# A graph kernel's third layer: its sums in two tables in place of four

**Profiler page.** One profiled execution on the slowest core, in us unless ns is written; L12 is line 12 of the kernel. 1 busy time (PEld: TensorE's weight loads), 2 busy tenths in 40 slices (PEclk: granted clock), 3 DMA queues, 4 the chain that ended last, 5 costly groups with the idle time before them and its releaser, 6 DMA issues. The chain is left out here.

```text
span 6563.1 us, 97234 instructions
## 1 busy us (share of the span) xinstructions
PE 4465.4 (68%) x17620; PEld 3407.7 (52%) x17621; DVE 4225.6 (64%) x10350; ACT 2825.5 (43%) x7829; POOL 4174.9 (64%) x3730
## 2 busy tenths in 40 slices
PE   7477766705565557755555555657788888888899
PEld 4344444403343335644444444436666676666688
DVE  4477777786666666744444444446788888888454
ACT  0144443453333332422222222223688888887443
POOL 0677777517777772288888888841777777776110
PEclk9677777856767778977777777779798888888899
DMA  6454544346666662277777777764766666665100
GB/s 205 125 131 131 132 131 130 93 136 202 203 200 202 200 200 71 71 104 105 104 104 104 105 103 104 104 154 172 211 190 192 187 184 191 187 192 153 39 31 29
DMA packets 644440, 920.30 MB, mean 140 GB/s; under 512 B 92783, under 2 KB 500943, under 8 KB 644272
## 3 DMA queue, kind: packets, MB, share of 16 engines
q0 software_dynamic: 277808, 587.53, 39.9%
q1 hardware_dynamic: 347024, 311.25, 16.6%
q10 hardware_dynamic: 19440, 19.79, 0.9%
HBM read 742.43 MB, written 175.77 MB: 140 GB/s over the span
## 5 line engine op out<-in xcount | busy, mean ns | idle before, releaser
L1667 POOL DMA_INDIRECT gcn<-c_update,c_target x832 | 1319.4, 1586 | 276.1 <-issue 222.8
L2043 POOL DMA_INDIRECT s_rows<-kv,s_idx x832 | 800.7, 962 | 399.7 <-issue 210.2
L1306 PE MATMUL psum<-g_rows,g_onehot 128*128 x1664 | 623.1, 538 | 599.3 <-ACT g_rows L1221 492.1
L662 POOL DMA_INDIRECT e_rows<-hrow,e_idx x832 | 817.4, 982 | 253.4 <-issue 237.3
L1198 POOL DMA_INDIRECT g_rows<-x,g_idx x784 | 786.4, 1003 | 249.7 <-issue 221.6
L1306 PEld LDWEIGHTS psum<-g_rows,g_onehot 128*128 128x128 f32 x1664 | 422.7, 268 | 799.7 <-issue 723.7
L1615 PE MATMUL psum<-c_same,c_onehot 128*128 128x128 f32 x1664 | 361.6, 385 | 646.1 <-DVEq L1593 645.9
L1615 PEld LDWEIGHTS psum<-c_same,c_onehot 128*128 128x128 f32 x1664 | 307.3, 276 | 750.6 <-DVEq L1593 434.0
L725 PE MATMUL psum<-e_rows,e_onehot 128*128 128x265 f32 x1664 | 602.8, 522 | 132.8 <-DVE acc L819 69.6
L1625 PE MATMUL psum<-support,c_mix 128*128 x1664 | 601.8, 528 | 0.0
L2098 ACT ACTIVATE s_rows<-s_rows 128x32 f32<-128x32 f32 x2496 | 549.3, 306 | 2.3
(11 more groups left out here) (358 smaller groups left out, 9176.0 us busy)
## 6 DMA issues: line engine op xcount, KB each, us to landing
g_attr<-in_edge_attr SPq DMA_DIRECT2D x196, 512.0 KB
c_srow<-rows_src SPq DMA_DIRECT2D x208, 256.0 KB
e_drow<-rows_dloc SPq DMA_DIRECT2D x208, 128.0 KB
s_drow<-rows_dloc SPq DMA_DIRECT2D x208, 128.0 KB
s_feat<-in_edge_feat SPq DMA_DIRECT2D x832, 32.0 KB
n_sums<-gcn SPq DMA_DIRECT2D x100, 256.0 KB
e_rows<-hrow,e_idx POOLq DMA_INDIRECT x832
gcn<-c_update,c_target POOLq DMA_INDIRECT x832
```

The lines of the kernel that those rows point to most:

```text
L662: pool.indirect_dma_start(rows[u][:, s, 0:D + H], None, k.hrow, bass.IndirectOffsetOnAxis(ap=idx[u][:, s:s + 1], axis=0)).then_inc(gathere ...
L1306: pe.matmul(k.psum[:, s, 0:D], onehot[q % 2][:, s, :], rows[:, bass.ds(m[q % 2 * GROUP + s], 1), :].rearrange("p o d -> p (o d)"), start=T ...
L1667: pool.indirect_dma_start(k.gcn[a], bass.IndirectOffsetOnAxis(ap=target[q][:, a:a + 1], axis=0), update[q][:, a, :], None, compute_op=ALU. ...
L2043: pool.indirect_dma_start(rows[at.u][:, st, 0:2 * D], None, k.kv, bass.IndirectOffsetOnAxis(ap=idx[at.u][:, st:st + 1], axis=0)).then_inc( ...
```

**Starting point.**

| what | before |
|---|---|
| time, median of 3 runs | 6556.53 us |
| the profiled execution's own time | 6564.97 us |
| its span in the profile | 6563.1 us |
| third layer's edge stage, first to last scatter | 2772.8 to 4345.2 us |
| GpSimd busy in 2772 to 4346 us | 1319.4 of 1574 us |
| mean share of the DMA engines there | 0.75 |

**Reference program.**

```python
def _L2_gnn_ref(x, edge_val, W, b, edge_row, edge_col):
    support = jnp.matmul(x, W)
    gathered = support[edge_col] * edge_val[:, None]
    out = jax.ops.segment_sum(gathered, edge_row, num_segments=x.shape[0])
    return out + b
...
x = _layernorm(x + _L2_gnn_ref(x, edge_weight, L2_gnn_W, L2_gnn_b, src, dst), axis=-1)
```

**Change tried.** Two tables are left. Steps 0 and 2 of a group add to table 0, steps 1 and 3 to table 1; a scatter still waits for all earlier ones to its table. The node stage loads two tables and makes one add. The zeros and their buffer are gone.

```diff
+TABLES = 2
-    k.gcn = [dram(f"gcn{a}", (NP, D)) for a in range(GROUP)]
+    k.gcn = [dram(f"gcn{a}", (NP, D)) for a in range(TABLES)]
...
-            pool.memset(zero[:], 0.0).then_inc(zeroed, 1)
...
-            act.wait_ge(zeroed, 1)
-            for table in k.gcn[2:]:
-                for half in table.rearrange("(h t p) d -> h p t d", h=2, p=P):
-                    act.dma_start(half, zero[:].unsqueeze(1).to_broadcast([P, NT // 2, D])).then_inc(table_out, 16)
...
                     for a in range(GROUP):
-                        wait_if_any(pool, scattered[a], g * 16)
+                        wait_if_any(pool, scattered[a % TABLES], g * 32 + a // TABLES * 16)
                         pool.sem_inc(passed, 1)
-                        pool.indirect_dma_start(k.gcn[a],
+                        pool.indirect_dma_start(k.gcn[a % TABLES],
                                                 bass.IndirectOffsetOnAxis(ap=target[q][:, a:a + 1], axis=0),
                                                 update[q][:, a, :], None, compute_op=ALU.add
-                                                ).then_inc(scattered[a], 16)
+                                                ).then_inc(scattered[a % TABLES], 16)
...
-                for a in range(GROUP):
+                for a in range(TABLES):
                     sp.dma_start(sums[b][:, a], pair(k.gcn[a], m)).then_inc(landed[b], 16)
...
-                both = lambda a: sums[b][:, a:a + 2].rearrange("p a t d -> p (a t d)")
-                ch.then(dve.tensor_tensor(both(0), both(0), both(2), ALU.add))
-                ch.then(dve.tensor_tensor(flat(y[b]), flat(y[b]), flat(sums[b][:, 1]), ALU.add))
+                for a in range(1, TABLES):
+                    ch.then(dve.tensor_tensor(flat(y[b]), flat(y[b]), flat(sums[b][:, a]), ALU.add))
```

More of the change, by code:

```diff
@@ L265, in prepare @@
         above = sb("p_above", [P, SEL_TILES, P])
-        zero = sb("p_zero", [P, D])
         bias_row = sb("p_bias", [P, D])
@@ L283, in prepare @@
         rows_stored, tables_stored = sem("p_rows_stored"), sem("p_tables_stored")
-        mask_ready, zeroed, table_out = sem("p_mask_ready"), sem("p_zeroed"), sem("p_table_out")
+        mask_ready, table_out = sem("p_mask_ready"), sem("p_table_out")
         bias_landed = sem("p_bias_landed")
@@ L1548, in gcn_edges @@
         srow_landed = [sem(f"c_srow_landed{q}") for q in range(RING)]
-        scattered = [sem(f"c_scattered{a}") for a in range(GROUP)]
+        scattered = [sem(f"c_scattered{a}") for a in range(TABLES)]
         setup, chain, passed = sem("c_setup"), sem("c_chain"), sem("c_passed")
@@ L1664, in _ @@
                     for a in range(GROUP):
-                        wait_if_any(pool, scattered[a], g * 16)
+                        wait_if_any(pool, scattered[a % TABLES], g * 32 + a // TABLES * 16)
                         pool.sem_inc(passed, 1)
-                        pool.indirect_dma_start(k.gcn[a],
+                        pool.indirect_dma_start(k.gcn[a % TABLES],
                                                 bass.IndirectOffsetOnAxis(ap=target[q][:, a:a + 1], axis=0),
                                                 update[q][:, a, :], None, compute_op=ALU.add
-                                                ).then_inc(scattered[a], 16)
-            for a in range(GROUP):
-                pool.wait_ge(scattered[a], 16 * PASSES * RING)
+                                                ).then_inc(scattered[a % TABLES], 16)
+            for a in range(TABLES):
+                pool.wait_ge(scattered[a], 16 * (STEPS // TABLES))
 def gcn_nodes(nc, k, gamma, beta, wq, wk, wv, bqkv):
@@ L1689, in gcn_nodes @@
         b_rows = sb("n3_b_rows", [P, 3, D])
-        sums = [sb(f"n3_sums{b}", [P, GROUP, 2, D]) for b in B]
+        sums = [sb(f"n3_sums{b}", [P, TABLES, 2, D]) for b in B]
         y = [sums[b][:, 0] for b in B]
@@ L1842, in add_sums @@
                 m = it * PAIRS + b
-                ch = Chain(dve, sum_chain, m * 5)
-                dve.wait_ge(landed[b], (it + 1) * (16 * GROUP))
-                both = lambda a: sums[b][:, a:a + 2].rearrange("p a t d -> p (a t d)")
-                ch.then(dve.tensor_tensor(both(0), both(0), both(2), ALU.add))
-                ch.then(dve.tensor_tensor(flat(y[b]), flat(y[b]), flat(sums[b][:, 1]), ALU.add))
+                ch = Chain(dve, sum_chain, m * 4)
+                dve.wait_ge(landed[b], (it + 1) * (16 * TABLES))
+                for a in range(1, TABLES):
+                    ch.then(dve.tensor_tensor(flat(y[b]), flat(y[b]), flat(sums[b][:, a]), ALU.add))
                 norm_stats(dve, ch, y[b], stats[b], mean_var[b], var_ready)
-                assert ch.n == 5
+                assert ch.n == 4
             def out_scale(it, b):
```

**Estimate beforehand.** GpSimd's scatter issue was taken to bound the third layer's edge stage, becoming bound by round trips with two tables. 6557 + 1250 added - 55 saved gave about 7750 us, range 7200 to 8180.

**Outcome.** The edit cost 6.8% of the run time.

The changed kernel takes 7004.44 us (median of 8 runs, 6996.94 to 7008.55), the kernel before 6557.59 us beside it: a ratio of 1.0678, 95% interval 1.0665 to 1.0691. It is 447 us slower. The profiled execution's spans are 6998.6 and 6563.1 us, 435.5 us apart.

A forecast was written before the change was run, and what follows sets the result against it.

The forecast's parts named there:

- The cause, which was foreseen: Third layer's edge stage: with two tables each scatter waits for the one two before, 2.2 us room; about 1250 us added.
- the landing time: Third layer's edge stage: a scatter lands near 5.0 us after its issue, giving 3.4 us a scatter.
- two bounds: Landing in the third layer's edge stage: 5.6 to 5.9 us from 81 waits, about 6.1 us from the stage's end.
- More in flight, longer to land: Third layer's edge stage: landing could shorten to 4.0 us with fewer scatters in flight, giving 2.9 us a scatter.
- The savings: Node stage: one add per pair and half the table loads gone, 30 to 60 us; zeros gone, 0 to 15 us.
- The other side: Edge stage: scatters land within 2.2 us, no wait appears, only savings stay, about 6500 us; chance of faster 0.05.

**Why the prediction was right in direction and far off in size.**

**The cause, which was foreseen.** In the third layer's edge stage GpSimd issues 832 scatters back to back, mostly one every 1.855 us (1.89 us on average). With four tables a scatter had 5.9 us between the end of an issue and the start of the scatter that waits for its landing, with two only 2.2 us. The main cause of the loss is that a scatter needs 3.1 to 3.6 us for this: the stage grew from 1572.4 to 2035.6 us, 463 us, as idle time of GpSimd before scatters (276.1 us before, 749.1 us after; the issues themselves took 9 us less). Four tables with nothing changed but the wait, two scatters back, took 7014.4 us and spent 2034.6 us in the same stage, while the rest of the change alone (no zeros, two tables loaded and one add in the node stage, but the scatters of before) took 6548.7 us beside 6559.4 us before. So it is the wait, not the tables.

**The step that failed: the landing time.** The prediction let a scatter land 5.0 us after its issue, a guess below two bounds of 5.6 to 6.1 us. By its sum two scatters take one issue, one landing and 0.2 us to start, 1.55 + 5.0 + 0.2 = 6.75 us, so 3.4 us a scatter and 1250 us added. Measured, landing and start together are 3.0 to 3.1 us with one scatter in flight (four tables, each scatter waiting for the one before it) and a mean of 3.06 and 3.63 us for the two waits of a group of four scatters with two in flight. A pair of scatters then takes 1.55 + 3.34 = 4.89 us, 2.45 us a scatter, 0.557 us more than before ((9.79 - 7.56) / 4, from the 9.79 and 7.56 us that a group took); 832 times that is the 463 us. The form of the sum held; the landing put into it was about 1.9 us too long.

**Where the two bounds went wrong.** First, 81 scatters of the kernel before had a landing named as what came last before them, and the prediction read this as landings of 5.6 to 5.9 us. But their idle time was the usual 0.30 us. With four tables and each scatter waiting for the one three before it in place of four, so with 4.0 us in place of 5.9 us, the kernel lost 43 us, not the 440 us that such landings would cost. A releaser's name without any idle time beyond the usual does not time the landing. Second, the prediction took the stage's end, 7.8 us from the last issue to the next stage's first instruction, less 1.7 us that another end of stage had cost, as landing. The DMA engines had gone quiet 1.9 us after the last issue. And the stretch does not follow the landing: in all five kernels with four tables it took 7.7 to 7.8 us, whether one, two, three or four scatters were in flight, and in the two with two tables 5.8 and 6.0 us. It goes with the number of tables, each of which GpSimd waits for at the end of the stage, about 1 us a table; why wasn't followed further.

**More in flight, longer to land.** The prediction allowed for a landing that shortens as fewer scatters are in flight, down to 4.0 us, and that was still too long. With one in flight the next scatter started 3.06 us after the issue on average, no sooner than for the shorter of the two waits with two in flight (3.06 us too). At the end of the stage, where the trace of the kernel before shows them singly, the bursts of data lie one behind the other with hardly any overlap, so there, with no load beside them, no queue was seen that could empty. What does lengthen a landing is another transfer beside it: with the 256 KB load that each group of four scatters needs made twice, the kernel with two tables took 7207.7 us, 203 us more. By this a part of the 463 us is the first load's: the longer of the two waits exceeds the other by 0.57 us a group, an estimate of 119 us.

**The savings.** Predicted were 30 to 60 us in the node stage and 0 to 15 us at the start, 55 us in the sum. The rest of the change alone saved 10.6 us. VectorE's add of 1.23 us did go from each of the 25 pairs, 31 us, and half the loads with it, but the node stage shrank only from 235.7 to 225.7 us. Within a pass its stores still come every 6.6 us (4972.17 to 4978.78 us, before 4519.79 to 4526.40 us); the gaps between the five passes became shorter (10.9 to 12.1 us of GpSimd's idle time in place of 12.8 to 13.4 us, 7 us in all), and the first pass by 3 us. VectorE did not set the pace within a pass; TensorE is busy for 165 of the 226 us, as it was for 166 of 236 us, but that it sets the pace wasn't tried. The zeros were as good as free: the first copy came 4 us earlier, the third layer's first scatter 1.2 us.

**The other side.** A landing within 2.2 us was given as the way to a faster kernel. The data alone need 1.8 to 1.9 us from the issue's end, and the waiting scatter starts another 1.1 us later.

**What to carry to other kernels.**

When a change shortens the distance between a transfer and the one that must wait for it, compare the room (distance times pace, less the issue) with a landing time read from the trace: the end of the burst of DMA traffic after a lone issue, plus about 1.1 us here. Buffers or tables in rotation are worth their cost up to the point where the wait is covered: here, with four tables, a wait for the scatter four before covered it, for the one three before lost 0.7%, two before 7.0%, one before 35% (a single run). Bytes and instructions saved on an engine that doesn't set its stage's pace bring little: 10.6 us for 26 MB less traffic (two tables of 6400 rows of 1 KB, each written once and loaded once less) and 31 us less of VectorE.

**What the hardware showed that was not expected.**

A scatter-add of 128 rows of 1 KB splits into about 1.55 us of issue, 0.4 us until data moves, 1.5 us of traffic and 1.1 us until a waiting scatter starts, and with two in flight the shorter of the two waits of a group (3.06 us from issue's end to start) is as long as with one. A 256 KB load beside a scatter does delay it: with two in flight, a second load in each group of four delayed one scatter by 1.02 us on average.
